# A vision tower on eight cores: the last Mamba unit in three pieces, one convolution later, an early semaphore clear, fillers, and the attention steps of a companion kernel

## The chip, the cores and the metric

One Trainium2 chip, 8 cores, one program on all of them, each core on 8 of the 64 images. Engines of a core: TensorE (PE; its weight loads are listed as PEld), VectorE (DVE), ScalarE (ACT), GpSimd (POOL), SyncE (SP), each with a queue of its own that runs in order. The metric is device time in microseconds of the slowest core; the cores do not exchange data, so it is the slowest core's own chain that counts.

## The reference, cut to what matters

Everything is float32; a token row has D = 192 numbers, an image has 36 tokens, a core holds 8 images = 288 tokens.

```
h = tokenizer(x)                                  # stem conv, offset conv, deformable conv: 64 x 36 x 192
h = h + mamba_both_ways(layernorm(h))             # below
h = h + ffn_block(layernorm(h))                   # masked 12-head attention or a mixing branch, then an MLP
h = h + rotary_attention(layernorm(h))            # q, k, v; q and k turned by cos/sin; softmax; projection
h = h + experts(layernorm(h))                     # top-2 of 8 experts plus a shared one

def mamba(h):                                     # run forward and on the flipped sequence, halves averaged
    u, z = split(h @ in_w.T)
    u = silu(conv_b + causal_depthwise_conv4(u))  # d_inner 384 = 3 tiles of 128
    dt, B, C = split(u @ xproj_w.T)               # 12 + 16 + 16
    delta = softplus(dt @ dt_w.T + dt_b)
    for state s in 16:   hs = exp(delta*A[s]) * hs + delta*u*B[s];   y += hs * C[s]
    return ((y + u*D) * silu(z)) @ out_w.T
```

## The kernel before

The program runs stage after stage on the same 288 tokens: tokenizer (to about 86 us), Mamba, a layer norm called `fln`, the first attention `fat` inside the block `ffn`, its MLP, a layer norm `aln`, the rotary attention (`rot`, then `aat`), and the experts. The residual sits in `R` (three tiles of 96 tokens). Between two stages that share memory `give_back` puts an all-engine barrier, a clear of the stage's semaphores on POOL and a second barrier (line 163).

**Mamba.** The 384 channels are 3 tiles of 128, so one plane is 128 x 864. The 32 units n are 16 states by two directions. Per unit ACT makes the decays `hs = exp(delta*a)` (three instructions, line 1192), POOL `bu = du*B` (line 1262), DVE the scan over `hs` and `bu` (line 1305), then the product with C (line 1313, `prod`; every third unit on POOL as `prod_p`), and PE adds the product to the sum `ps_y` by an identity matmul of 512 and 352 columns (line 1074, functions `add`, `total`, `total_pooled`). Units whose product is DVE's are `own`. There are two buffers of `hs` and two of `prod`: the decays of unit n wait for the product (or scan) of unit n-2, and the product of an own unit waits until PE has added the own unit two before it. `skips` adds u*D to the same sum. The second direction needs its three convolutions (`other_conv(0..2)`, line 1008, 8 matmuls each) out of PE, copied by ACT (`copy_conv`, line 1144); after decays(6) ACT takes one SiLU over all three (line 1226, between two table loads) and goes on with decays(7). After the last unit DVE makes y tile by tile (line 1359): tile 0 waits until PE has added the first 512 columns of unit 31 (`half_summed`), tiles 1 and 2 until it has added all. PE multiplies each tile of y with the output projection (line 1123), DVE adds the result to `R` (line 1363), and `give_back` follows.

**fln.** PE starts with 24 warm-up passes (line 141), then transposes the normalised tiles (line 792); DVE makes statistics and scaled tiles.

**Attention** (`attention`, used for `fat` and `aat`). Four pairs of images p = 0..3. Per pair: PE scores (lines 1468, 1469; they need the masked keys `kb`, line 1427, made by DVE and in `aat` partly by POOL), DVE maximum and subtraction (`center`, lines 1576 and 1580), ACT exp (line 1541), PE transposes (`turn`, 1494), ACT copy (1552), PE weighting (`weigh`, 1509), DVE normalisation (1588, 1592), PE transposes back. The values are made by PE in two halves (`values`, 1480 and 1482), copied by ACT (1545) and spread by DMAs (1443): per half three transfers on ACT's queue and three on SP's. PE begins an attention with `wait_all(pe, after["banks"])`, values(0), warm-up passes, scores(0). In `aat` the banks are those of the rotary stage just before it: that wait is for all 4 plain copies and all 4 sine products (`sin_done`), although values(0) writes into a bank of an early one. DVE's masked keys of `aat` follow the last sine product.

The order on each engine is the order in which the code is written.

Of the kernel before, what the change touches and what calls it, by code (L numbers as in the profile page):

```python
# [83 lines left out]
XP = B_ROW + 2 * N_STATE  # L84
FAR = 1e30
RING = 4
HS_RING = 2
# [786 lines left out]
def mamba(nc, weights, R, ident, bcD, later_weights, diags, taken):  # L874
# [7 lines left out]
    with ExitStack() as ctx:  # L882
        m = Mem(nc, ctx, "mb", taken)
        featT = m.sb("feat", [DH, 2, TOK])
# [23 lines left out]
        S, UNITS = N_STATE, 2 * N_STATE  # L908
        EXP_LN = "natural_log_exp_and_others"
        pooled = [n for n in range(UNITS - POOL_LAG) if n % 3 == 1]  # L910
# [10 lines left out]
        decay_done, bu_done, scan_done, c_done, sum_done = m.sems("decay_done bu_done scan_done c_done sum_done")  # L921
        half_summed, gated, out_mm, out_added = m.sems("half_summed gated out_mm out_added")
        cp_done, sum_p_done = m.sems("cp_done sum_p_done")
        row_mm, row_copied = m.sems("row_mm row_copied")

        def flat(t):
# [73 lines left out]
        def _(pe):  # L1000
# [70 lines left out]
            def add(x, n):  # L1071
                for at in range(0, YCOLS, BANK):
                    at_cols = slice(at, min(at + BANK, YCOLS))
                    last = pe.matmul(ps_y[:, at_cols], ident[:], flat(x)[:, at_cols], start=n == 0, stop=n == UNITS - 1)  # L1074
                    if n == UNITS - 1 and at == 0:
                        last.then_inc(half_summed, 1)
                return last
# [25 lines left out]
            gates()  # L1103
            for k in range(DT):
                other_conv(k)
            for n in range(UNITS):
                if n - POOL_LAG in pooled:
                    total_pooled(n - POOL_LAG)
                if n in own:
                    total(n)  # L1110
                if n == 0:
                    skips(0)
                if n == 6:
                    xproj(1)
                if n == 8:
                    dt_(1)
                if n == 11:
                    skips(1)
            pe.wait_ge(*W_out.ready)
            for k in range(DT):  # L1120
                pe.wait_ge(gated, k + 1)
                for t in range(TILES):
                    last = pe.matmul(out_banks[t][0:TP, 0:D], y[:, k, t * TP:(t + 1) * TP], W_out["w"][:, k, :],
                                     start=k == 0, stop=k == DT - 1)
                    if k == DT - 1:
                        last.then_inc(out_mm, 1)

        @run_on(nc.scalar)
        def _(act):
# [85 lines left out]
            for n in range(UNITS):  # L1215
# [3 lines left out]
                if n == 0:  # L1219
                    copy_gates()  # L1220
                if 2 <= n < 2 + DT:
                    copy_conv(n - 2)
                if n == 6:
# [44 lines left out]
        def _(dve):  # L1268
# [38 lines left out]
            def times_c(n):  # L1307
# [3 lines left out]
                if i >= 2:  # L1311
                    dve.wait_ge(sum_done, i - 1)
                dve.tensor_tensor(prod[i % 2][:], hs[n % HS_RING][:, 0:YCOLS].rearrange("p (k t) -> p k t", t=TOK),  # L1313
                                  c_row[n % ROW_RING][:].unsqueeze(1).to_broadcast([P, DT, TOK]), ALU.mult).then_inc(c_done, 1)

            def own_conv(k):

# [26 lines left out]
            for n in range(UNITS):  # L1344
                scan(n)
                if n in own:
                    times_c(n)
                if n == 8:
                    dt_rows(1)
                if n == 13:  # L1350
                    other_steps()
            dve.wait_ge(sum_p_done, len(pooled))
            dve.wait_ge(z_done, 1)
            for k in range(DT):
                if k == 0:
                    dve.wait_ge(half_summed, 1)
                else:
                    dve.wait_ge(sum_done, len(own))
                dve.tensor_tensor(y[:, k, :], ps_y[:, k * TOK:(k + 1) * TOK], z_gate[:, k, :], ALU.mult).then_inc(gated, 1)
# [26 lines left out]
def attention(nc, ctx, tag, ident, kmask, vals, k, q, featT, w_v, rows, ctxT, after, extras, dve_masks, pool_masks, then_dve, then_sync, first_fill, tail):  # L1386
# [8 lines left out]
    with ExitStack() as bank_ctx:  # L1395
# [41 lines left out]

        def spread_values(queue, half, i):

            queue.wait_ge(v_copied, half + 1)  # L1440
            at = 4 * half + i
            for r in range(H3):
                queue.dma_start(vals.spread[r * POS:(r + 1) * POS, at:at + 3:2, r].rearrange("t i g x -> t i (g x)"),  # L1443
                                vals.plain[i * ROW_B:i * ROW_B + POS, 2 * half:2 * half + 2, r].rearrange(
                                    "t p g x -> t p (g x)")).then_inc(v_in[half], 16)

        @run_on(nc.sync)
        def _(sp):
            sp.wait_ge(vals.set_up, 2)
            for half in range(2):  # L1450
                if half == 1 and then_sync:
                    then_sync(sp)
                spread_values(sp, half, 0)

# [83 lines left out]
        def _(act):  # L1538
# [16 lines left out]
            def copy_c(p, u):  # L1555
# [5 lines left out]
                last.then_inc(c_copied, 1)  # L1561

            act.wait_ge(vals.set_up, 2)
            wait_all(act, after["values"])
            copy_values(0)
            spread_values(act, 0, 1)
            skewed([exps, copy_p, None, copy_c], [(0, lambda: copy_values(1)), (1, lambda: spread_values(act, 1, 1))])
            tail_act(act)
# [339 lines left out]
def rotary_attention(nc, ctx, weights, R, ident, norm, vals, values_free, next_norm):  # L1908
# [68 lines left out]
    def project_tail(banks, copied, sub_done, p_copied, cx_done):  # L1977
# [39 lines left out]
        def tail_dve(dve):  # L2017
# [20 lines left out]
        {"mask": kmask.ready, "k": ([(turned[0], 1)], [(turned[1], 1)]), "q": [(turned[2], 1), (turned[3], 1)],  # L2038
         "banks": [(copied, 4), (sin_done, 4)], "values": values_free},
        None, [(0, 0), (1, 0), (1, 1), (1, 2), (1, 3)], [(0, 1), (0, 2), (0, 3)], None, None, 5, project_tail)  # L2040
# [420 lines left out]
```

## Time and profile before

| | us |
|---|---|
| median of 3 runs (lowest, highest) | 329.67 (329.66, 334.87) |
| the profiled execution, its own time | 331.01 |
| span of its slowest core (core 0) | 329.7 |
| spans of cores 1 to 7 | 328.9, 327.9, 325.2, 326.7, 327.8, 327.1, 328.2 |
| core 0, busy: PE, DVE, ACT, POOL | 280.0, 234.5, 159.0, 108.2 |
| core 0, mean granted TensorE clock | 0.947 of full |

How to read it: busy shares are averages over stages with different limits, so each edit is read in its own stage: which wait ends last there. A row of a timeline has its start in us from the span's start, its length, the engine, the line, the operation, what it writes and reads, a count, and in brackets how long the engine sat idle before it and what ended that. The granted clock of a stretch is a mean of two levels, 1.00 (2.4 GHz) and 0.50 (1.2 GHz).

### The profile page before, as it was taken

Reading aid. Unit: us, or ns where it says so; the run is one execution under the profiler, and the core shown is the slowest. Engines: PE = TensorE matmul, PEld = TensorE weight load, DVE = VectorE, ACT = ScalarE, POOL = GpSimd, SP = SyncE. Lnnn points to the kernel's source line nnn. Section 1 sums busy time; section 2 is a strip of 40 time slices with the busy share of each in tenths; the row PEclk is TensorE's granted clock in tenths of the full one; section 3 lists DMA queues with packets and bytes.
Section 4 is the critical chain, followed back from the end, with each engine's and each line's share of the span. In section 5 each row is a group of like instructions: output and inputs, shape, how many; then the busy total and the mean of one; then the engine's idle time right before and its main releaser. Section 6 shows DMA issues by size and latency. Waiting matters only on the chain. (4 is left out here: it accounts for less than half of the span.)

```text
span 329.7 us, 4958 instructions; the slowest of 8 cores (325.2 to 329.7 us)
## 1 busy us (share of the span) xinstructions
PE 280.0 (85%) x1810; PEld 199.4 (60%) x1810; DVE 234.5 (71%) x402; ACT 159.0 (48%) x320; POOL 108.2 (33%) x81
## 2 busy tenths in 40 slices
PE   8998769799899998777655687979898989899997
PEld 7456659688756753443222247658877567677665
DVE  0759999692568879999999984275816586469651
ACT  1859986700177667754444531545262146342120
POOL 1000000000025999959999912512300460000000
PEclk9959979989995699997999997999999999999999
DMA  6856950000004998496995000010000010000000
GB/s 141 209 96 164 229 141 29 26 27 2 0 0 67 205 231 215 118 202 152 197 248 128 0 0 0 0 21 13 0 3 0 0 22 10 0 1 2 0 0 27
DMA packets 19367, 24.11 MB, mean 73 GB/s; under 512 B 6567, under 2 KB 16062, under 8 KB 19216
## 3 DMA queue, kind: packets, MB, share of 16 engines
q1 hardware_dynamic: 18336, 23.58, 31.2%
q10 hardware_dynamic: 1008, 0.24, 0.4%
q8 instruction: 14, 0.23, 0.3%
q14 instruction: 9, 0.07, 0.1%
HBM read 23.00 MB, written 0.33 MB: 71 GB/s over the span
## 5 line engine op out<-in xcount | busy, mean ns | idle before, releaser
L1262 POOL TENSOR_TENSOR mb_bu<-mb_du,mb_b_row 128x864 f32<-128x864 f32 x31 | 61.6, 2020 | 3.9 <-DVE mb_du L1288 3.9
L1074 PE MATMUL mb_ps_y<-mb_prod,ident 128*128 128x512 f32 (+1 forms) x88 | 38.5, 564 | 21.5 <-DVE mb_prod L1313 21.3
L1305 DVE TENSOR_TENSOR_SCAN mb_hs<-mb_hs,mb_bu 128x864 f32<-128x864 f32 x22 | 42.9, 1948 | 1.0 <-ACT mb_hs L1192 1.0
L1074 PEld LDWEIGHTS mb_ps_y<-mb_prod,ident 128*128 128x128 f32 x88 | 15.7, 195 | 43.1 <-DVE mb_prod L1313 31.7
L432 PE MATMUL tok_ring<-tok_wts,tok_stem_pt 120*32 120x432 f32 (+1 forms) x240 | 37.0, 580 | 2.3 <-DVE tok_wts L669 2.3
L433 PE MATMUL tok_ring<-tok_wts,tok_stem_pt 120*32 120x144 f32 (+1 forms) x240 | 34.8, 305 | 0.0
L1192 ACT ACTIVATE mb_hs<-mb_free,mb_a_neg 128x288 f32<-128x288 f32 x48 | 20.1, 472 | 23.9 <-DVE mb_prod L1313 20.9
L801 POOL TENSOR_TENSOR R<-R,mb_x 96x576 f32<-96x576 f32 x1 | 1.4, 1402 | 89.5 <-ACT mb_x L781 89.5
L433 PEld LDWEIGHTS tok_ring<-tok_wts,tok_stem_pt 120*32 120x32 f32 (+1 forms) x240 | 28.0, 118 | 3.5
L669 DVE TENSOR_TENSOR tok_wts<-tok_wts,tok_coords_b 120x2880 f32<-120x2880 f32 (+3 forms) x12 | 25.9, 2159 | 0.4
L1192 ACT ACTIVATE mb_hs<-mb_delta,mb_a_neg 128x288 f32<-128x288 f32 x48 | 21.6, 492 | 8.4 <-DVE mb_prod L1313 6.5
L1313 DVE TENSOR_TENSOR mb_prod<-mb_hs,mb_c_row 128x864 f32<-128x864 f32 x22 | 23.3, 1057 | 3.1 <-PE mb_ps_y L1074 2.4
L2108 PE MATMUL exp_ps<-ahead_eln_feat,w_exp_w 96*128 96x288 f32 x96 | 24.7, 411 | 0.2 <-DVE exp_hh L2259 0.2
L544 ACT ACTIVATE tok_wts<-tok_coords_b,tok_pix_xy 120x576 f32<-120x576 f32 x35 | 24.8, 771 | 0.0
L2108 PEld LDWEIGHTS exp_ps<-ahead_eln_feat,w_exp_w 96*128 96x128 f32 x96 | 17.8, 190 | 6.4 <-issue 1.2
L1248 POOL TENSOR_TENSOR mb_prod_p<-mb_kept,mb_c_row 128x864 f32<-128x864 f32 x10 | 20.2, 2023 | 1.0 <-DVE mb_kept L1305 1.0
L1305 DVE TENSOR_TENSOR_SCAN mb_kept<-mb_hs,mb_bu 128x864 f32<-128x864 f32 x10 | 19.5, 1948 | 1.3 <-ACT mb_hs L1192 1.3
L432 PEld LDWEIGHTS tok_ring<-tok_wts,tok_stem_pt 120*32 120x32 f32 (+1 forms) x240 | 15.8, 114 | 3.1 <-DVE tok_wts L669 3.1
L665 DVE TENSOR_SCALAR tok_wts<-tok_wts 120x2880 f32<-120x2880 f32 (+3 forms) x12 | 13.8, 1153 | 4.4 <-ACT tok_wts L544 4.4
L1074 PE MATMUL mb_ps_y<-mb_prod_p,ident 128*128 128x512 f32 (+1 forms) x40 | 16.2, 528 | 0.0
L2187 ACT ACTIVATE exp_h<-exp_ps,w_exp_b 128x288 f32<-128x288 f32 (+1 forms) x14 | 6.2, 496 | 16.9 <-PE exp_ps L2108 16.9
L551 ACT ACTIVATE tok_sampled<-tok_ring 128x432 f32<-128x432 f32 x8 | 4.2, 525 | 19.4 <-PE tok_ring L433 19.4
(414 smaller groups left out, 584.2 us busy)
## 6 DMA issues: line engine op xcount, KB each, us to landing
mb_c_row<-bc_scratch SPq DMA_DIRECT2D x31, 144.0 KB, 7.6
mb_b_row<-bc_scratch SPq DMA_DIRECT2D x30, 144.0 KB, 7.7
tok_coords_b<-offset_scratch SPq DMA_DIRECT2D x7, 540.0 KB, 8.1
w_exp_w<-in_e_w SPq DMA_DIRECT2D x6, 384.0 KB
tok_w_dcn<-in_dcn_w SPq DMA_DIRECT2D x1, 1152.0 KB, 8.8
w_mlp_w<-in_ffn_w SPq DMA_DIRECT2D x2, 576.0 KB
tok_patches<-in_patches SPq DMA_DIRECT2D x6, 168.0 KB, 4.2
w_inp_w<-in_in_w SPq DMA_DIRECT2D x1, 576.0 KB
```

What stands on the lines that cost most here:

```text
L432: pe.matmul(out[c * QUAD:(c + 1) * QUAD, 0:MAIN], lhs, w[0:rows, k, 0:MAIN], start=k == 0, stop=k == KT - 1)
L433: last = pe.matmul(out[CHUNKS * QUAD:P, c * REST:(c + 1) * REST], lhs, w[0:rows, k, MAIN:SMP], start=False, stop=k == KT - 1 and c == CHUN ...
L544: last = act.activation(y.rearrange("p (h s) -> p h s", h=2) if n == 0 else y, src, ACT.Abs, bias=pix_xy[:, 1 + k:2 + k])
L665: dve.tensor_scalar(y[:, a:b, :], y[:, a:b, :], 1.0, 1.0, ALU.min, ALU.subtract).then_inc(haty_done, 1)
L669: dve.tensor_tensor(w, w, coords_b[:, n, 1, :].unsqueeze(1).to_broadcast([PT, b - a, SMP]), ALU.mult).then_inc(wts_done, 1)
L1074: last = pe.matmul(ps_y[:, at_cols], ident[:], flat(x)[:, at_cols], start=n == 0, stop=n == UNITS - 1)
L1192: last = act.activation(hs[n % HS_RING][:, k * TOK:(k + 1) * TOK], (delta, delta1)[d][:, k, :], ACT.Exp, scale=a_neg[:, k, s:s + 1])
L1248: pool.tensor_tensor(prod_p[i % 2][:], kept[i % 2][:], c_row[n % ROW_RING][:].unsqueeze(1).to_broadcast([P, DT, TOK]), ALU.mult).then_inc( ...
L1262: pool.tensor_tensor(bu[n % RING][:], du[d][:], b_row[n % ROW_RING][:].unsqueeze(1).to_broadcast([P, DT, TOK]), ALU.mult).then_inc(bu_done, 1)
L1305: dve.tensor_tensor_scan(o, a, x, 0.0, ALU.mult, ALU.add).then_inc(scan_done, 1)
L1313: dve.tensor_tensor(prod[i % 2][:], hs[n % HS_RING][:, 0:YCOLS].rearrange("p (k t) -> p k t", t=TOK), c_row[n % ROW_RING][:].unsqueeze(1). ...
L2108: last = pe.matmul(bank[g][0:rows(q), 0:TOK], lhs, featT[:, h, :], start=h == 0, stop=h == 1)
```

## The change

1. In Mamba `other_conv(2)` moves on PE from before total(0) to after total(2), and `copy_conv(2)` on ACT from after decays(4) to after decays(5).
2. Unit 31's product is three instructions of one tile each, with a semaphore after each (`last_c`); PE adds them tile by tile, in four matmuls; y of tile 0 waits for PE's second tile (its 64 columns in the first bank finish that bank), tiles 1 and 2 for the third.
3. The tokenizer's semaphores are cleared by POOL at Mamba's start; the barrier at its end clears Mamba's alone.
4. After the output projection PE runs `warm_up(pe, halves[1], ident, 3)`, three products of the identity.
5. In both attentions ACT loads the exponential's table ahead of the value copy, and two of each half's six spread DMAs are ACT's and four SP's (three and three before).
6. In `aat` the wait on the banks is for two plain copies and two sine products.

```diff
-        m = Mem(nc, ctx, "mb", taken)
+        m = Mem(nc, ctx, "mb")
...
+        nc.clear_and_free_semaphores(taken)
...
             def add(x, n):
...
-                    last = pe.matmul(ps_y[:, at_cols], ident[:], flat(x)[:, at_cols], start=n == 0, stop=n == UNITS - 1)
-                    if n == UNITS - 1 and at == 0:
-                        last.then_inc(half_summed, 1)
+                    last = pe.matmul(ps_y[:, at_cols], ident[:], flat(x)[:, at_cols], start=n == 0, stop=False)
...
-            for k in range(DT):
-                other_conv(k)
-            for n in range(UNITS):
+            other_conv(0)
+            other_conv(1)
+            for n in range(UNITS - 1):
...
+                if n == 2:
+                    other_conv(2)
...
+            for k in range(DT):
+                pe.wait_ge(last_c, k + 1)
+                for a, b in pieces(k):
+                    last = pe.matmul(ps_y[:, a:b], ident[:], flat(prod[own.index(UNITS - 1) % 2])[:, a:b], start=False,
+                                     stop=b == BANK or b == YCOLS)
+                last.then_inc(last_sum, 1)
             pe.wait_ge(*W_out.ready)
...
+            warm_up(pe, halves[1], ident, 3)
...
-                if 2 <= n < 2 + DT:
-                    copy_conv(n - 2)
+                if n in (2, 3, 5):
+                    copy_conv((2, 3, 5).index(n))
...
+            def last_times_c():
...
+                for k in range(DT):
+                    dve.tensor_tensor(prod[i % 2][:, k, :], hs[n % HS_RING][:, k * TOK:(k + 1) * TOK], c_row[n % ROW_RING][:],
+                                      ALU.mult).then_inc(last_c, 1)
...
-                if k == 0:
-                    dve.wait_ge(half_summed, 1)
-                else:
-                    dve.wait_ge(sum_done, len(own))
+                dve.wait_ge(last_sum, min(k + 2, DT))
...
-                spread_values(sp, half, 0)
+                spread_values(sp, half, [(0, 0), (1, 0), (2, 0), (0, 1)])
...
+            act.preload_act_table_set(EXP_LN)
             act.wait_ge(vals.set_up, 2)
             wait_all(act, after["values"])
             copy_values(0)
-            spread_values(act, 0, 1)
+            spread_values(act, 0, [(1, 1), (2, 1)])
...
-         "banks": [(copied, 4), (sin_done, 4)], "values": values_free},
+         "banks": [(copied, 2), (sin_done, 2)], "values": values_free},
```

PE in Mamba before, from the third convolution (line 1008) through total(0), the skips (1068) and total(2):

```order
L1008 MATMUL mb_free<-mb_u_pre,diag_taps 128x288
L1008 MATMUL mb_free<-mb_u_pre,diag_taps 128x8x35
L1008 MATMUL mb_free<-mb_u_pre,diag_taps 128x8x34
L1008 MATMUL mb_free<-mb_u_pre,diag_taps 128x8x33
L1074 MATMUL mb_ps_y<-mb_prod,ident 128x512
L1074 MATMUL mb_ps_y<-mb_prod,ident 128x352
L1068 MATMUL mb_ps_y<-mb_u,diag_skip 128x288
L1068 MATMUL mb_ps_y<-mb_u,diag_skip 128x224
L1068 MATMUL mb_ps_y<-mb_u,diag_skip 128x64
L1068 MATMUL mb_ps_y<-mb_u,diag_skip 128x288
L1074 MATMUL mb_ps_y<-mb_prod,ident 128x512
L1074 MATMUL mb_ps_y<-mb_prod,ident 128x352
```

The same place in the changed program (its lines are one higher):

```order
L1075 MATMUL mb_ps_y<-mb_prod,ident 128x512
L1075 MATMUL mb_ps_y<-mb_prod,ident 128x352
L1069 MATMUL mb_ps_y<-mb_u,diag_skip 128x288
L1069 MATMUL mb_ps_y<-mb_u,diag_skip 128x224
L1069 MATMUL mb_ps_y<-mb_u,diag_skip 128x64
L1069 MATMUL mb_ps_y<-mb_u,diag_skip 128x288
L1075 MATMUL mb_ps_y<-mb_prod,ident 128x512
L1075 MATMUL mb_ps_y<-mb_prod,ident 128x352
L1009 MATMUL mb_free<-mb_u_pre,diag_taps 128x288
L1009 MATMUL mb_free<-mb_u_pre,diag_taps 128x8x35
L1009 MATMUL mb_free<-mb_u_pre,diag_taps 128x8x34
L1009 MATMUL mb_free<-mb_u_pre,diag_taps 128x8x33
```

The third convolution has moved behind total(0), the four skips and total(2).

ACT at the start of `aat` before, from the rotary stage's four copies (`rot_plain`) through the value copy, the spread DMAs and the first exp (`aat_prob`):

```order
L1954 ACTIVATE rot_plain<-rot_ps 96x288 x4
L1545 ACTIVATE val_plain<-aat_ps_v 100x24x16
L1443 DMA val_spread<-val_plain 36x2x68 x3
L1541 ACT_TABLE_LOAD
L1541 ACTIVATE aat_prob<-aat_prob 100x432
L1545 ACTIVATE val_plain<-aat_ps_v 100x24x16
```

and in the changed program:

```order
L1974 ACTIVATE rot_plain<-rot_ps 96x288 x4
L1582 ACT_TABLE_LOAD
L1564 ACTIVATE val_plain<-aat_ps_v 100x24x16
L1462 DMA val_spread<-val_plain 36x2x68 x2
L1560 ACTIVATE aat_prob<-aat_prob 100x432
L1564 ACTIVATE val_plain<-aat_ps_v 100x24x16
```

The table load now stands ahead of the value copy, and one DMA fewer stands between that copy and the first exp; `fat` has the same rows.

## Rows read from the trace of the kernel before

**Rows 1.** Timeline of VectorE, core 0, Mamba's first units.

```profile
117.87 1.06 DVE L1313 TENSOR_TENSOR mb_prod<-mb_hs,mb_c_row 128x864 f32<-128x864 f32 x1 [2.41 <-PE mb_ps_y L1074]
...
127.11 1.96 DVE L1305 TENSOR_TENSOR_SCAN mb_kept<-mb_hs,mb_bu 128x864 f32<-128x864 f32 x1 [0.41 <-ACT mb_hs L1192]
```

**Rows 2.** Timeline of ScalarE, core 0, same stretch.

```profile
114.46 0.50 ACT L1144 ACTIVATE mb_u<-mb_free,w_scn_cols 128x288 f32<-128x288 f32 x1 [1.17 <-PE mb_free L1008]
...
116.32 0.50 ACT L1144 ACTIVATE mb_u<-mb_free,w_scn_cols 128x288 f32<-128x288 f32 x1
...
120.83 1.35 ACT L1192 ACTIVATE mb_hs<-mb_delta,mb_a_neg 128x288 f32<-128x288 f32 x3 [0.51 <-DVE mb_kept L1305]
```

**Rows 3.** Timeline of TensorE, core 0: total(2) and total(3); Mamba's last unit; the fln stage.

```profile
119.14 3.06 PE L1074 MATMUL mb_ps_y<-mb_prod,ident 128*128 128x512 f32 x8
...
195.09 1.68 PE L1074 MATMUL mb_ps_y<-mb_prod,ident 128*128 128x512 f32 x4
...
202.11 4.50 PE L141 MATMUL fln_ps_t<-ident 128*96 128x128 f32 x24 [2.06 <-PEq L164]
```

**Rows 4.** Timeline of VectorE, core 0, end of Mamba and start of fln.

```profile
196.31 1.31 DVE L1359 TENSOR_TENSOR mb_y<-mb_ps_y,mb_z_gate 128x288 f32<-128x288 f32 x3 [1.32 <-PE mb_ps_y L1074]
...
202.11 0.88 DVE L738 BATCH_NORM_STATS2 fln_stats<-R 96x6 f32<-96x192 f32 x3 [1.67 <-PEq L164]
```

**Rows 5.** Line 163 on core 0 (the barrier's clear): count, duration min/median/max in ns, starts.

```profile
L163 POOLq EVENT_SEMAPHORE_RANGE_CLEAR  x2: 308/351/394, 200.8 to 201.4; - x2
```

**Rows 6.** Core 0 by stretches: us, busy PE, PEld, DVE, ACT, POOL, granted clock, DMA share, GB/s.

```profile
202.10:206.00 3.90, 3.89 (x20) 3.90 (x21) 2.87 (x13) 1.47 (x2) 2.42 (x5) 0.56 0.00 0
```

**Rows 7.** Timeline of TensorE, core 0, from the tokenizer's end to Mamba's layer norm.

```profile
86.11 2.83 PE L141 MATMUL mln_ps_t<-ident 128*96 128x128 f32 x24 [0.83 <-PEq L713]
```

**Rows 8.** Timeline of TensorE's weight loads, core 0: fln's transposes.

```profile
206.34 0.57 PEld L792 LDWEIGHTS fln_ps_t<-ident,fln_x 96*96 96x96 f32 x6
```

**Rows 9.** Core 2: fln's statistics and transposes, `fat`'s first and last maximum, and a stretch as in rows 6.

```profile
198.37 0.88 DVE L738 BATCH_NORM_STATS2 fln_stats<-R 96x6 f32<-96x192 f32 x3 [1.67 <-PEq L164]
...
201.57 0.50 PEld L792 LDWEIGHTS fln_ps_t<-ident,fln_x 96*96 96x96 f32 x6 [0.58 <-DVE fln_x L751]
...
211.38 0.61 DVE L1576 TENSOR_REDUCE fat_top<-fat_ps_s 100x12 f32<-100x432 f32 x1 [2.75 <-PE fat_ps_s L1469]
...
222.04 0.61 DVE L1576 TENSOR_REDUCE fat_top<-fat_ps_s 100x12 f32<-100x432 f32 x1 [0.83 <-PE fat_ps_s L1469]
...
215.00:222.00 7.00, 6.78 (x45) 4.83 (x46) 3.33 (x10) 2.46 (x6) 2.69 (x3) 0.51 0.08 17
```

**Rows 10.** Timeline of `fat`, core 0: ScalarE, its DMA queue, and VectorE.

```profile
215.07 3.05 ACTq L1443 DMA_DIRECT2D val_spread<-val_plain  x3
218.15 1.28 ACT L1541 ACT_TABLE_LOAD   x1 [3.12 <-issue]
...
216.22 0.61 DVE L1576 TENSOR_REDUCE fat_top<-fat_ps_s 100x12 f32<-100x432 f32 x1 [2.75 <-PE fat_ps_s L1469]
...
221.54 0.61 DVE L1576 TENSOR_REDUCE fat_top<-fat_ps_s 100x12 f32<-100x432 f32 x1
...
223.09 0.23 DVE L1588 RECIPROCAL fat_rden<-fat_ps_c 100x12 f32<-100x12 f32 x1 [0.30 <-PE fat_ps_c L1510]
...
223.84 0.61 DVE L1576 TENSOR_REDUCE fat_top<-fat_ps_s 100x12 f32<-100x432 f32 x1
```

**Rows 11.** Timeline of `aat`, core 0: TensorE, VectorE, GpSimd.

```profile
262.46 0.35 PE L1480 MATMUL aat_ps_v<-w_rot_w,ahead_aln_feat 96*64 96x192 f32 x1 [0.64 <-DVE rot_sin L1964]
...
266.20 0.61 DVE L1576 TENSOR_REDUCE aat_top<-aat_ps_s 100x12 f32<-100x432 f32 x1 [0.78 <-PE aat_ps_s L1469]
...
267.37 1.53 DVE L1427 TENSOR_TENSOR aat_kb<-rot_k,w_msk_k 96x432 f32<-96x432 f32 x1
268.82 0.59 DVE L1576 TENSOR_REDUCE aat_top<-aat_ps_s 100x12 f32<-100x432 f32 x1
...
267.03 1.40 POOL L2046 TENSOR_TENSOR R<-R,w_prj_b 96x576 f32<-96x576 f32 x1
```

## The prediction on record

> **What bounds the kernel now.** I read the spans of the cores first: core 0 is the slowest, and since the cores exchange nothing, its chain is what counts. Then the page's view in 40 slices, where VectorE is full through the whole of Mamba and no engine is full after it, then the timelines stage by stage. Three things are to be seen. In Mamba VectorE goes from one scan or product to the next, so that only a wait of VectorE's matters there: it has one of 2.41 us before the product of unit 3, put down to PE, and one of 0.41 us before scan(7), put down to ACT [rows 1]. Between Mamba and fln all engines stand in a barrier of some 1.7 us [rows 4], and after it core 0's TensorE has a granted clock of 0.56, so mostly its lower level, 1.2 GHz [rows 6]. In the attentions engines hand one pair of images to the next, and each wait has to be followed [rows 10, 11].
>
> The sum is made against the profiled execution, 331.01 us with a span of 329.7; 1.3 us lie around the span and are not touched. The median of the runs shown, 329.67, is 1.34 below that execution, and I take the differences over to it unchanged. A measurement of this kernel can tell about 2% from no change, 6.6 us.
>
> **One convolution later.** ACT copies the second convolution at 114.46 and the third at 116.32 [rows 2], so the third holds PE for 1.86 us, and total(0), for which prod(3) waits, stands right behind it. With it out of the way prod(3) starts at 117.87 - 1.86 = 116.01. That is the gain, if it lasts. But the SiLU of the second direction needs all three convolutions, sits on ACT between decays(6) and decays(7), and scan(7) already waits for those decays [rows 1]. PE after the edit: total(2) starts at 119.14 - 1.86 = 117.28 (nothing else of PE's was ahead of it), takes half of 3.06 [rows 3], so 1.53, and the convolution its 1.86: 120.67. The copy stands on ACT ahead of decays(6) and takes some 0.45 (its row says 0.50, the pipeline takes a little back): decays(6) can start at 121.12, where it started at 120.83 before [rows 2]. From there to scan(7) everything is one queue of ACT's (decays, table, SiLU, table, decays) with an unchanged length, so scan(7) comes 0.29 later, and all that follows it on a full VectorE too. The gained 1.86 turns into waits before scan(6) and scan(7). I take +0.29. The other end is that the copy is early enough and decays(6) waits for scan(4) alone: then -1.86.
>
> **The last unit by tiles.** y of tile 0 starts at 196.31 after 1.32 of waiting for PE [rows 4], and PE is in its sums without a gap from 195.09 on, 1.68 us for four matmuls [rows 3]. Three smaller products make the first tile ready sooner, but PE comes to it no sooner; and tile 0 now waits for one matmul more, the 64 columns that finish the first bank. I take +0.15 for it, from 1.68/4 = 0.42 for a matmul of 432 columns on average, scaled down to 64 and doubled for the fixed part; the ends are -0.3 (if PE's first tile is really ahead) and +0.42.
>
> **Barrier, clear and fillers.** Two range clears start at 200.8 and 201.4 and take 0.31 and 0.39 [rows 5]; with its drain one is worth between 0.35 and 0.6, and I take 0.55. The clear that moves to Mamba's start stands on POOL ahead of two memsets needed some microseconds later, so it costs nothing there; if that cover were gone it would cost the same 0.55. The fillers are three products, six passes; 24 such passes take 2.83 at full clock [rows 7], so 0.71. PE was done 2.06 before the next stage [rows 3], VectorE 1.67 [rows 4], so PE had 0.39 to spare: the barrier now waits 0.71 - 0.39 = 0.32 for PE. Together with the 0.15 above: +0.15 + 0.32 - 0.55 = -0.08.
>
> **What the fillers may buy.** On core 0 fln's 24 warm-up passes take 4.50 at a clock of 0.56 [rows 3, 6], and the transposes start at 206.34 [rows 8], 4.23 after the statistics. On core 2 the same distance is 201.57 - 198.37 = 3.20, and there PE waits for the normalised tiles [rows 9]. So the low clock costs 1.03. What decides? Idle time of 0.83 at the tokenizer's end was followed by 24 passes in 2.83, at full clock [rows 7]; idle time of 2.06 was followed by the low clock on core 0 and not on core 2. The fillers cut the idle time to about 1.0 to 1.1, nearer to the first. I take -1.03; the other end is 0.
>
> **First attention.** ACT's three DMA issues take 3.05 and the table load 1.28 behind them [rows 10], so exp(0) waits for ACT and not for VectorE's subtraction. One issue fewer and the early load bring it about 2 us forward. But center(2) at 221.54 starts without a wait, VectorE being busy with router sums till then [rows 10]; it stays. What is left is the wait of 0.30 before the normalisation of pair 0 and about 0.1 of handing on to center(3) at 223.84: -0.40. Ends: 0, and -2.0 if the order of VectorE were to matter less than I think. The fourth DMA on SP's queue comes at most one issue later (about 1.0 from 3.05/3), and weigh(0), the only one to wait for it, has been brought forward by no more than that.
>
> **Rotary attention.** values(0) starts after 0.64 of waiting for the last sine product [rows 11]; without that, PE's values, warm-up and scores(0) come 0.64 sooner, and center(0), which waited 0.78 for them, so far too: 265.56. VectorE's next masked keys then are issued at about 266.7 instead of 267.37. This matters beyond 0.64: before, that instruction took 1.53, where others of its kind take about 0.6, since it ran beside POOL's addition to R, 267.03 to 268.43, and ended only after it [rows 11]. Issued at 266.7, it is waiting while POOL is still in its last masked keys (to about 267.07) and should get its turn then, before the addition: done at 267.53, so center(1) at about 267.5 instead of 268.82. I take -1.3 for center(1) and, one behind the other, exp(1), weigh(0), center(3) and the rest of the stage. POOL's addition is delayed by half a microsecond, which nobody needs for 10 us. Ends: 0, if the addition wins, and -1.35.
>
> The Trainium skill says (SBUF — State Buffer, Who interferes with whom) that a VectorE instruction with two SBUF inputs and a GpSimd one that reads SBUF exclude each other for a whole instruction, and that the order of issue decides who blocks. By that rule the instruction that queues first goes first, as I take it; the row of 1.53 beside 1.40 agrees with the exclusion, and no row here shows this very pair in the other order.
>
> **Sum.** +0.29 - 0.08 - 1.03 - 0.40 - 1.30 = -2.52, so the profiled execution would come to 328.5 and the median to 327.1, 0.8% below: no difference that 2% can tell.
>
> **The rivals.**
> - *The convolution pays.* Against it is scan(7)'s wait for ACT [rows 1], for it that my margin is only 0.29 us. If decays(6) goes right behind scan(4), the term is -1.86 instead of +0.29: 327.1 - 2.15 = 325.0.
> - *The other kind of core.* On core 2 the clock stayed full in fln and fell in `fat` instead: 0.51 from 215 to 222 [rows 9]; first to last maximum 222.04 - 211.38 = 10.66 against 223.84 - 216.22 = 7.62 on core 0 [rows 10], 3.04 more. PE's idle time there is the wait for the late exp(0), which the edit fills. If the slowest core is of this kind, it gives 3.04 + 0.40 + 1.30 + 0.08 - 0.29 = 4.5 back, and the next slowest decides: about 325.3.
> - *The port goes to POOL.* Then the rotary attention gives nothing: 327.1 + 1.3 = 328.4. For it: 0.3 us of margin only, on inferred POOL ends.
> - *The fillers do not hold the clock.* Against: the tokenizer's end. 327.1 + 1.03 = 328.1.
> - *The clock falls in the first attention of the slowest core, slower side.* The mechanism is core 2's, placed on core 0: with ACT ahead, PE finishes its pairs in a rush and then waits for center(2), which has not moved, so idle time is shifted rather than removed. It decides from the point where that wait is as long as core 2's was before. Price 3.04: 327.1 + 3.0 = 330.1, slower than before. For it: core 2, which kept the clock in fln, lost it in `fat`; against it: PE's work between is the same and less spread. The Trainium skill (TensorE: Matmul & The Clock Gate, What's actually happening) has the gate follow how busy PE has been of late, observed from a point that does not start with the kernel, so that the same program can lose the clock at different places; cores 0 and 2 here agree with that.
>
> **How the numbers follow.** My sum 0.45; the convolution pays 0.12; the other kind of core 0.10; port to POOL 0.13; fillers without effect 0.10; the clock falls on core 0 0.10. The range from 324.8 to 329.3 holds all but the last and a little at either end. Faster by over 2% (under 323.1) needs two lucky cases at once: 0.04. Slower by over 2% (over 336.3) needs something I have not seen: 0.02. Within: 0.94.
>
> **What would show it.** prod(3) with a wait of about 0.6 and scan(6) and scan(7) with waits of some 2 us between them in all, scan(7) 127.40 - 116.01 = 11.4 after prod(3), where it was 127.11 - 117.87 = 9.24; one range clear at the barrier; 24 passes of fln in about 2.8 and transposes 3.2 after the statistics; center(0) to center(3) of `fat` 7.2; the fourth masked keys of `aat` short and POOL's addition behind it. The prediction is wrong if scan(7) stays 9.2 after an earlier prod(3), if fln's clock stays low, or if a granted clock of 0.5 shows in `fat` on the slowest core.

## The result, and the profile after

The changed kernel took 327.50 us (median of 6 runs, 326.67 to 329.57) against 330.47 for the kernel before (6 runs): a ratio on record of 0.9932, 95% interval 0.9909 to 0.9956, or some 2.2 us of gain; the two medians lie 3.0 apart, and I go by the ratio. The forecast was 2.5 us less, 0.8%. In the profiles of e5 to e12 some cores, in e6 all eight, had a granted clock of 0.81 for about half of the span; such cores are left out of the readings of single cores unless a sentence says otherwise.

The spans of the cores in the profiled execution after (329.57 us, the slowest of the six) show that the change did more than the time tells:

```profile
core 0: 323.0 us, clock 0.968
core 1: 321.5 us, clock 0.973
core 2: 321.4 us, clock 0.977
core 3: 324.2 us, clock 0.958
core 4: 328.3 us, clock 0.948
core 5: 327.0 us, clock 0.953
core 6: 323.1 us, clock 0.958
core 7: 318.4 us, clock 0.979
```

Six cores end between 318.4 and 324.2, where all eight ended between 325.2 and 329.7 before; two others set the time. Counted from the tokenizer's end, all eight took 243.4 to 244.3 before; now six take 236.8 to 240.6, and cores 4 and 5 take 243.8 and 243.7. I read core 3 first, which like core 0 of the kernel before had its clock at the lower level for some 13.6 us around the start of Mamba's scans. VectorE there, scan(0), prod(3), scan(6) and scan(7), which answer to [rows 1]:

```profile
102.28 1.97 DVE L1315 TENSOR_TENSOR_SCAN mb_hs<-mb_hs,mb_bu 128x864 f32<-128x864 f32 x1 [0.97 <-ACT mb_hs L1202]
...
113.56 1.06 DVE L1323 TENSOR_TENSOR mb_prod<-mb_hs,mb_c_row 128x864 f32<-128x864 f32 x1 [0.59 <-PE mb_ps_y L1075]
...
120.12 1.97 DVE L1315 TENSOR_TENSOR_SCAN mb_hs<-mb_hs,mb_bu 128x864 f32<-128x864 f32 x1 [0.69 <-ACT mb_hs L1202]
...
125.02 1.96 DVE L1315 TENSOR_TENSOR_SCAN mb_kept<-mb_hs,mb_bu 128x864 f32<-128x864 f32 x1 [1.84 <-ACT mb_hs L1202]
```

The wait for PE has gone from 2.41 to 0.59, and two waits for ACT have come: prod(3) to scan(7) takes 11.46 instead of 9.24. ScalarE on the same core shows why: the copy of the third convolution (line 1154) waits 2.34 and stands ahead of decays(6).

```profile
118.34 0.50 ACT L1154 ACTIVATE mb_u<-mb_free,w_scn_cols 128x288 f32<-128x288 f32 x1 [2.34 <-PE mb_free L1009]
118.74 1.34 ACT L1202 ACTIVATE mb_hs<-mb_delta,mb_a_neg 128x288 f32<-128x288 f32 x3
```

The end of Mamba and fln on core 3, VectorE and TensorE, answer to [rows 3, 4, 8]; the stretch answers to [rows 6], the clear to [rows 5]:

```profile
189.85 1.95 DVE L1315 TENSOR_TENSOR_SCAN mb_hs<-mb_hs,mb_bu 128x864 f32<-128x864 f32 x1
...
194.33 1.26 DVE L1378 TENSOR_TENSOR mb_y<-mb_ps_y,mb_z_gate 128x288 f32<-128x288 f32 x3 [1.30 <-PE mb_ps_y L1125]
...
199.88 0.88 DVE L739 BATCH_NORM_STATS2 fln_stats<-R 96x6 f32<-96x192 f32 x3 [1.43 <-PEq L165]
...
197.90 0.83 PE L142 MATMUL mb_hs<-ident 128*128 128x128 f32 x6
199.89 2.83 PE L142 MATMUL fln_ps_t<-ident 128*96 128x128 f32 x24 [1.15 <-PEq L165]
203.09 0.70 PE L793 MATMUL fln_ps_t<-ident,fln_x 96*96 96x96 f32 x6 [0.37 <-DVE fln_x L752]
...
199.80:203.10 3.30, 2.85 (x25) 2.66 (x25) 2.87 (x13) 1.49 (x2) 2.44 (x5) 1.00 0.00 0
...
L164 POOLq EVENT_SEMAPHORE_RANGE_CLEAR  x1: 395/395/395, 199.1 to 199.1; - x1
```

One clear is left, VectorE stands 1.43 in the barrier instead of 1.67, fln's 24 passes take 2.83 at the full clock instead of 4.50, and the transposes come 203.09 - 199.88 = 3.2 after the statistics, on this core and on all the others.

In `fat` and `aat` on core 3, VectorE and GpSimd, answering to [rows 10, 11]; in `fat` no core's clock falls any more:

```profile
212.89 0.61 DVE L1596 TENSOR_REDUCE fat_top<-fat_ps_s 100x12 f32<-100x432 f32 x1 [2.75 <-PE fat_ps_s L1488]
...
218.09 0.60 DVE L1596 TENSOR_REDUCE fat_top<-fat_ps_s 100x12 f32<-100x432 f32 x1
...
219.78 0.60 DVE L1596 TENSOR_REDUCE fat_top<-fat_ps_s 100x12 f32<-100x432 f32 x1
...
261.48 0.61 DVE L1596 TENSOR_REDUCE aat_top<-aat_ps_s 100x12 f32<-100x432 f32 x1
...
262.64 0.85 DVE L1446 TENSOR_TENSOR aat_kb<-rot_k,w_msk_k 96x432 f32<-96x432 f32 x1
263.42 0.59 DVE L1596 TENSOR_REDUCE aat_top<-aat_ps_s 100x12 f32<-100x432 f32 x1
...
262.99 1.77 POOL L2066 TENSOR_TENSOR R<-R,w_prj_b 96x576 f32<-96x576 f32 x1
```

First to last maximum of `fat` is 6.89, where it was 7.62 and on core 2 10.66. In `aat` the masked keys take 0.85 and POOL's addition 1.77: where the keys waited for the addition, the addition now waits for the keys.

What sets the time of this execution is a stage that the change doesn't touch (in the other five, which have no trace, the slowest core ends at 325.3 to 326.9, and what sets theirs is not known). On core 4 the clock fell behind the rotary attention and stayed low for ten microseconds (stretches of core 4, then the same stretch of core 3):

```profile
268.00:276.80 8.80, 7.17 (x76) 5.95 (x75) 6.28 (x27) 4.84 (x17) 0.00 (x0) 1.00 0.01 3
276.90:287.10 10.20, 10.20 (x38) 7.83 (x38) 0.63 (x4) 2.69 (x6) 0.00 (x0) 0.50 0.00 0
...
276.90:287.10 10.20, 10.07 (x59) 8.12 (x60) 3.96 (x17) 3.92 (x10) 0.00 (x0) 1.00 0.00 0
```

Core 4 got through 38 matmuls where core 3 got through 59. From the first addition to `R` behind `aat` to the end, cores 4 and 5 take 56.4 and 56.3 us, the six others 51.4 to 51.5; on the kernel before all eight took 51.4 to 51.5.

### The profile page after: what moved, and what is told of

Its sections match the earlier page's. It is cut to its first block and busy times, and to the rows that moved or that the text cites. A ratio compares the mean times of both kernels' runs of the same rounds, so it can differ in the third digit from the quotient of the medians.

```text
span 328.3 us, 4980 instructions; the slowest of 8 cores (318.4 to 328.3 us)
## 1 busy us (share of the span) xinstructions
PE 280.6 (85%) x1820; PEld 201.2 (61%) x1820; DVE 233.6 (71%) x404; ACT 159.2 (48%) x320; POOL 108.4 (33%) x81
## 5 line engine op out<-in xcount | busy, mean ns | idle before, releaser
L1075 PE MATMUL mb_ps_y<-mb_prod,ident 128*128 128x512 f32 (+1 forms) x84 | 36.9, 566 | 22.1 <-DVE mb_prod L1323 22.1
L433 PE MATMUL tok_ring<-tok_wts,tok_stem_pt 120*32 120x432 f32 (+1 forms) x240 | 35.3, 557 | 2.3 <-DVE tok_wts L670 2.3
L434 PE MATMUL tok_ring<-tok_wts,tok_stem_pt 120*32 120x144 f32 (+1 forms) x240 | 33.2, 296 | 0.0
L434 PEld LDWEIGHTS tok_ring<-tok_wts,tok_stem_pt 120*32 120x32 f32 (+1 forms) x240 | 27.0, 114 | 2.9
L1323 DVE TENSOR_TENSOR mb_prod<-mb_hs,mb_c_row 128x864 f32<-128x864 f32 x21 | 22.2, 1057 | 1.7 <-issue 1.0
L433 PEld LDWEIGHTS tok_ring<-tok_wts,tok_stem_pt 120*32 120x32 f32 (+1 forms) x240 | 15.3, 111 | 3.1 <-DVE tok_wts L670 3.1
L666 DVE TENSOR_SCALAR tok_wts<-tok_wts 120x2880 f32<-120x2880 f32 (+3 forms) x12 | 13.8, 1154 | 4.3 <-ACT tok_wts L545 4.3
L2279 DVE SCALAR_TENSOR_TENSOR exp_hh<-exp_ps,w_exp_b,exp_h 128x288 f32<-128x288 f32 (+1 forms) x14 | 6.6, 512 | 11.9 <-PE exp_ps L2128 11.8
```

Of the source, the lines that this page charges most:

```text
L433: pe.matmul(out[c * QUAD:(c + 1) * QUAD, 0:MAIN], lhs, w[0:rows, k, 0:MAIN], start=k == 0, stop=k == KT - 1)
L434: last = pe.matmul(out[CHUNKS * QUAD:P, c * REST:(c + 1) * REST], lhs, w[0:rows, k, MAIN:SMP], start=False, stop=k == KT - 1 and c == CHUN ...
L666: dve.tensor_scalar(y[:, a:b, :], y[:, a:b, :], 1.0, 1.0, ALU.min, ALU.subtract).then_inc(haty_done, 1)
```

## The experiments

All are the changed kernel with one thing altered, unless said otherwise. A single stage mostly repeats on all cores with the same clock there to within a few hundredths of a microsecond (exceptions are named), so distances inside a stage are read from one profile. Only e5, the combined versions and the repeat were run often enough to be timed.

**The convolution back in its old place** (e1), and **right behind total(0)** (e5):

```diff
 e1:         other_conv(1)
+            other_conv(2)
...
-                if n == 2:
-                    other_conv(2)
...
-                if n in (2, 3, 5):
-                    copy_conv((2, 3, 5).index(n))
+                if 2 <= n < 2 + DT:
+                    copy_conv(n - 2)
 e5:
-                if n == 2:
+                if n == 0:
                     other_conv(2)
-                if n == 0:
                     skips(0)
```

> The changed kernel with the third convolution back in its old place on PE and its copy back on ACT. Theory (moving it costs time where the clock is low in Mamba's start): on cores where the granted clock is at its lower level for some 10 us there, scan(0) to scan(7) comes back from 21.1 to 20.7 us; where it is low for some 13.6 us, from 22.7 to 22.3; where it is never low, 19.0 stays; all later stages are as in the changed kernel. Rival (the move pays, prod(3) waits no more): scan(0) to scan(7) grows by 1.2 to 1.9 us on the cores with the low clock.

> The changed kernel with the third convolution on PE right behind total(0), ahead of the skips and total(2); its copy on ScalarE stays behind decays(5). Theory (the 0.35 us lost is only that the convolution comes behind the skips and total(2), 3.1 us late, and its copy holds decays(6)): scan(0) to scan(7) falls from 21.1 to 19.0 to 19.5 us on cores whose clock is low for some 10 us, and from 22.7 to about 20.5 where it is low for some 13.6; the median falls by 1 to 2 us against the changed kernel's, ratio to before 0.987 to 0.990. Rival (something else, such as the rows of C that arrive by DMA, is next): scan(0) to scan(7) stays above 20.5 on all cores with a low clock.

VectorE of core 1 in e1 and of core 7 in e5, both with a low clock for some 13.6 us there: scan(0), prod(3), scan(7).

```profile
102.41 1.97 DVE L1314 TENSOR_TENSOR_SCAN mb_hs<-mb_hs,mb_bu 128x864 f32<-128x864 f32 x1 [0.97 <-ACT mb_hs L1201]
...
115.55 1.06 DVE L1322 TENSOR_TENSOR mb_prod<-mb_hs,mb_c_row 128x864 f32<-128x864 f32 x1 [2.46 <-PE mb_ps_y L1075]
...
124.79 1.96 DVE L1314 TENSOR_TENSOR_SCAN mb_kept<-mb_hs,mb_bu 128x864 f32<-128x864 f32 x1 [0.41 <-ACT mb_hs L1201]
```

```profile
104.74 1.97 DVE L1314 TENSOR_TENSOR_SCAN mb_hs<-mb_hs,mb_bu 128x864 f32<-128x864 f32 x1 [0.97 <-ACT mb_hs L1201]
...
116.01 1.06 DVE L1322 TENSOR_TENSOR mb_prod<-mb_hs,mb_c_row 128x864 f32<-128x864 f32 x1 [0.56 <-PE mb_ps_y L1075]
...
125.25 1.96 DVE L1314 TENSOR_TENSOR_SCAN mb_kept<-mb_hs,mb_bu 128x864 f32<-128x864 f32 x1 [0.33 <-ACT mb_hs L1201]
```

Scan(0) to scan(7) is 22.74 in the changed kernel, 22.38 with the convolution back, 20.51 with it right behind total(0). On cores with some 10 us of low clock the three are 21.07, 20.72 and 19.01; on cores whose clock did not fall there it is 19.01 in the changed kernel, too, as on core 1 of the kernel before. (Core 2 of the changed kernel took 19.90 at full clock: VectorE waits there 0.18 for a row of C that comes by DMA, and 1.07 ahead of prod(6) with no releaser named.) So the move costs 0.35 where the clock falls and nothing where it doesn't, and what it was after, 1.7 to 1.9 us, is there once the convolution goes only behind total(0) and not behind the skips and total(2). Both theories held, for e5 in its distances; e5's own time said little (ratio 0.9973, interval 0.9807 to 1.0139).

**Fillers and the clear.** e2 takes the fillers out; e6 takes them out with the convolution in its old place; e11 keeps them and puts the tokenizer's clear back at the barrier.

```diff
 e2, e6:
-            warm_up(pe, halves[1], ident, 3)
 e11:
-        m = Mem(nc, ctx, "mb")
+        m = Mem(nc, ctx, "mb", taken)
...
-        nc.clear_and_free_semaphores(taken)
```

> The changed kernel without the six filler passes after the output projection. Theory (they keep TensorE's clock up through the barrier and cost the barrier some 0.3 us): from the end of the last addition to R to fln's statistics 1.43 goes to 1.1 us, and on some of the cores statistics to transposes goes from 3.20 to 4.23, with a granted clock of 0.50 there. Rival (one range clear fewer is what keeps the clock, the idle time being shorter): 3.20 on all eight cores, and the fillers cost 0.3 us for nothing.

> The changed kernel without fillers and with the third convolution in its old place, so that the cores reach the barrier as in the kernel before. Theory (fillers hold the clock): some cores, above all those whose clock was low for 13.6 us in Mamba's start, show 0.50 in fln and 4.23 from statistics to transposes, as cores 0, 4 and 5 of the kernel before. Rival (the shorter barrier is enough): 3.20 on all eight.

> The changed kernel with the tokenizer's semaphores cleared at the barrier behind Mamba again. Theory (a clear costs 0.49 there, and the fillers alone also hold the clock): last addition to R to fln's statistics 1.92 instead of 1.43, statistics to transposes 3.20 on all cores. Rival (only the shorter barrier holds the clock): 4.23 on some cores.

Core 1 of e2: the barrier is 1.18, TensorE idles 1.57 and the 24 passes still take 2.83. The third line is the barrier of core 3 in e11.

```profile
199.90 0.88 DVE L739 BATCH_NORM_STATS2 fln_stats<-R 96x6 f32<-96x192 f32 x3 [1.18 <-PEq L165]
...
199.90 2.83 PE L142 MATMUL fln_ps_t<-ident 128*96 128x128 f32 x24 [1.57 <-PEq L165]
...
199.56 0.88 DVE L739 BATCH_NORM_STATS2 fln_stats<-R 96x6 f32<-96x192 f32 x3 [1.92 <-PEq L165]
```

Statistics to transposes was 3.20 on all eight cores of e2 and, in e10 below, on the six cores that count. (e6 shows 3.20 on all eight as well, but with its 24 passes at a clock of 0.81, so it adds nothing.) My theory, that the fillers hold the clock, falls: with the shorter barrier they are not needed, and they cost 1.43 - 1.18 = 0.25. In e11 the barrier was 1.92, so a clear is worth 0.49; four cores kept 3.20 there, with the fillers and the longer barrier. Three of its other four showed 3.96 to 4.07, but these are among the cores left out, so they prove nothing. What is shown is that without fillers and with the early clear 14 cores out of 14 kept the clock, where 4 out of 8 did before. Whether fillers alone would have been enough stays open, and so does whether the clock needs either: no run of the changed kernel leaves out both, and the other edits in Mamba come ahead of this barrier too.

**ScalarE's order in the attentions back** (e3: table load behind the DMA issues, three DMAs on each queue) and **the wait on the banks back** (e4: `(copied, 4), (sin_done, 4)`).

> The changed kernel with ScalarE's order in both attentions as before: the table load behind the DMA issues, three spread DMAs on each queue. Theory (the late first exponential is what leaves TensorE idle in the first attention, and the wait on the banks is what counts in the rotary one): in the first attention, first maximum to last maximum goes from 6.89 to 7.62 on cores that keep the clock and to about 10.6 on those that lose it, and some lose it; in the rotary attention, first maximum to second stays at 1.95, and first to last goes up by no more than 0.3 from 6.26. Rival (the clock falls in the first attention only because it stayed up in fln, not for the idle time): it does not matter which order, no core loses it; and in the rotary attention the gain comes from the early exponential, so that first to last goes up by 0.6 or more.

> The changed kernel with the rotary attention waiting again for all four copies and all four sine products. Theory (the masked keys of VectorE lose their turn at the port to POOL's addition to R): first product of the rotary stage to values(0) goes from 6.24 to 6.92, the fourth masked keys take about 1.5 instead of 0.86, POOL's addition 1.40 instead of 1.78, and the last maximum comes 1.34 later, counted from the stage's first product. Rival (the wait was hidden, the early table load gives the gain): the last maximum comes no more than 0.5 later.

In e3, `fat`'s first to last maximum is 7.49 to 7.63 on six cores; on cores 2 and 6 the clock fell again (core 2's first and last maximum, and the stretch):

```profile
214.41 0.61 DVE L1595 TENSOR_REDUCE fat_top<-fat_ps_s 100x12 f32<-100x432 f32 x1 [2.75 <-PE fat_ps_s L1488]
...
224.98 0.61 DVE L1595 TENSOR_REDUCE fat_top<-fat_ps_s 100x12 f32<-100x432 f32 x1 [0.84 <-PE fat_ps_s L1488]
...
218.45:228.60 10.15, 10.15 (x74) 7.78 (x72) 5.54 (x18) 3.35 (x9) 2.69 (x3) 0.50 0.06 12
```

That is 10.57, though fln kept its clock on these cores, as it had on core 2 before [rows 9]. With ScalarE's old order the clock fell in `fat` on 5 of 8 cores before and 2 of 8 in e3, with the new one on none of 60 in the other versions. So in these runs the loss came only with the old order and its late exponential, and not on every core that has it; the new order gives 0.60 to 0.74 on a core that keeps the clock and 3.7 on one that doesn't. In `aat` first to second maximum stayed at 1.94, first to last grew by 0.34, close to the theory's 0.3 and away from the rival's 0.6.

In e4 the keys wait for the addition again (core 0, VectorE's fourth masked keys and POOL's addition):

```profile
262.06 1.53 DVE L1446 TENSOR_TENSOR aat_kb<-rot_k,w_msk_k 96x432 f32<-96x432 f32 x1
...
261.72 1.41 POOL L2066 TENSOR_TENSOR R<-R,w_prj_b 96x576 f32<-96x576 f32 x1
```

The keys of 262.06, behind the addition's start at 261.72, end 0.46 after it; the last maximum comes 17.62 after the weight load of the stage's first product instead of 16.25, some 1.37 later. That is the time of the kernel before: from the first maximum to the last e4 takes 6.93 and the kernel before 6.92, so the new order of ScalarE gives nothing in `aat` while the wait is there. With the old order (e3) the last maximum is 0.34 late, so the shorter wait by itself is worth 1.03, and the last 0.34 needs both edits.

**The last unit as before** (e7).

> The changed kernel with Mamba's last unit as in the kernel before (one product, sums in two matmuls, y of tile 0 behind the first bank). Theory (tiles cost one matmul and win nothing): the last scan to y of tile 0 goes from 4.47 back to 4.36, everything else as in the changed kernel. Rival (the tiles win where the sums of the units before are not late): the distance grows.

The last scan to y is 4.36 on cores 0 and 1, where the changed kernel has 4.47 on all eight (on core 3, from the rounded rows, 194.33 - 189.85 = 4.48), so the tiles cost 0.11.

**More warm-up behind the rotary attention** (e8: `warm_up(pe, v1, ident, 2)` ahead of the first two transposes made 5 and 4).

> The changed kernel with 6 and 4 more warm-up passes (instead of 4 and 4, now 10 and 8) ahead of the first two transposes of the layer norm behind the rotary attention. Theory (the clock falls in the experts on some cores because TensorE idles 0.85 and 0.69 us before these transposes): no core shows 0.50 behind the rotary attention, and the first addition to R to the gate's weights is 6.32 on all, the gate to the end 45.1 to 45.2. Rival (it is lost for the low use of the array in the transposes and the gate themselves): one to three cores still show it, with 7.2 to 7.8.

Core 0 of e8, with TensorE's idle time ahead of the two transposes at 0.17 and 0.24, and its clock after them:

```profile
274.51 0.37 PE L849 MATMUL aat_ps_p<-ident,eln_x 96*96 96x96 f32 x2 [0.17 <-DVE eln_x L842]
...
276.04 0.37 PE L849 MATMUL aat_ps_p<-ident,eln_x 96*96 96x96 f32 x2 [0.24 <-DVE eln_x L842]
...
278.00:288.00 10.00, 10.00 (x51) 7.62 (x51) 3.83 (x15) 5.02 (x9) 0.00 (x0) 1.00 0.00 0
```

No core of e8 lost the clock there, nor one of the two versions below that have these passes: 0 of 24. In the ten other traces of this change and its variants it was lost on 20 of 80, and on none of 8 in the kernel before. On the cores not left out it is 0 of 12 against 14 of 56. That speaks for the theory and is not yet a proof: e3, without these passes, has 0 of 8 as well. With ScalarE's old order (the kernel before and e3) it is 0 of 16, with the new one and without the passes 14 of 48. These counts suggest that the new order has a part in it; how is not shown.

**The versions built from this**, timed with the changed kernel on one chip: e9 has the convolution right behind total(0), the last unit as before and the passes of e8; e10 drops the fillers from it; e12 is the changed kernel again.

> The changed kernel with three edits in one: the third convolution right behind total(0), the last unit as in the kernel before, and the six and four warm-up passes more in the layer norm behind the rotary attention. Theory: each edit keeps its own stage's distance, so that scan(0) to scan(7) is 19.0 to 20.5, last scan to y 4.36, first addition to R to the gate 6.32 on all cores; the slowest core ends 1.5 to 2.5 us earlier than the changed kernel's, ratio to before 0.983 to 0.988. Rival (the slowest core is set by the tokenizer's end and the gains fall on other cores): ratio 0.990 to 0.995, as the changed kernel's.

> As the kernel with the three edits, and without the fillers after the output projection. Theory (the fillers are not needed once the barrier has one clear fewer): end of the last addition to R to fln's statistics 1.18 and 3.20 from there to the transposes on all cores, 0.25 us less than with fillers, too little to be told apart by the time. Rival (they are needed at some of the points where the clock can fall): 4.23 on some cores, and 0.3 to 0.8 us more than with fillers.

> The changed kernel once more, on the same chip as the two versions built from it. Theory: ratio to before 0.991 to 0.995; in its trace, cores with a low clock of some 10 us in Mamba's start show 21.1 from scan(0) to scan(7), one to three cores show a low clock in the experts. Rival (the first measurement was of one chip): ratio outside 0.989 to 0.998.

| version | ratio to the kernel before | 95% interval |
|---|---|---|
| e12, the changed kernel | 0.9928 | 0.9887 to 0.9968 |
| e9, three edits | 0.9860 | 0.9828 to 0.9892 |
| e10, and no fillers | 0.9858 | 0.9819 to 0.9897 |

Both beat the kernel before by 1.4% and the changed kernel by 0.7%, some 2.3 us; the intervals of e9 and e12 still touch, so the second step is likely and not settled by the times alone, while its parts are by the distances. With and without fillers can't be told apart, as expected; in e10's trace the barrier was 1.19 and statistics to transposes took 3.20. e12 repeats the first result.

## Why the prediction held, and where it didn't

Point by point, core 3 after against core 0 before:

| step | forecast | found |
|---|---|---|
| the convolution, to scan(7) | +0.29 | +0.40 (e1: +0.36) |
| last unit by tiles | +0.15 | +0.11 |
| fillers and one clear fewer | -0.23 | -0.24 (+0.25 and -0.49) |
| fln's clock | -1.03 | -1.03 |
| first attention | -0.40 | -0.73 |
| rotary attention | -1.30 | -1.38 |
| sum | -2.52 | -2.87 |

From the tokenizer's end to the last instruction that core took 240.6 against 243.6, 3.0 less.

The convolution went as the step said: prod(3) came forward, and the copy of the third convolution ahead of decays(6) took the gain and 0.3 to 0.4 more. The rotary attention came out at about the size forecast: 0.69 of earlier scores, and the rest from the masked keys that now get through ahead of POOL's addition. The Trainium skill's rule of the exclusive pair (SBUF — State Buffer, Who interferes with whom) agrees in both orders: 1.53 beside 1.41 in e4, 0.85 beside 1.77 in the changed kernel. But the step put all 1.30 down to the wait on the banks, and that alone is worth 1.03; the other 0.34 comes only with ScalarE's new order (e3, e4).

Three steps missed. "What the fillers may buy": the size was right and the cause wrong, since e2 and six cores of e10 keep fln's clock without them; the shorter barrier is what these runs share, and that it is the cause is argued, not shown. The first attention was mis-sized, -0.40 for what measured -0.73: center(2), which was to stay, came 0.12 earlier (5.20 behind the first maximum, 5.32 before), and from it to center(3) it is 1.69 instead of 2.30, where I had counted the wait of 0.30 and 0.1 behind it. I had overlooked that center(3) also stood right behind PE's last scores; these ended 0.05 ahead of it on core 0 before and end 0.95 ahead of it on core 3 now:

```profile
223.44 0.35 PE L1468 MATMUL fat_ps_s<-fat_kb,ffn_q 96*64 96x216 f32 x1
...
218.48 0.35 PE L1487 MATMUL fat_ps_s<-fat_kb,ffn_q 96*64 96x216 f32 x1
```

And the sum spoke of one kind of core. The other kind, whose clock fell in `fat`, gained what the rival of that name said: no core loses the clock there now. That the slowest core nevertheless improved by only 2.2 us has, in the profiled execution, a cause I did not have among the rivals: the clock now falls on some cores in the experts, 4.9 us late on cores 4 and 5 and 1.4 to 4.9 in the other versions, where no core of the profile before was late. So the agreement of the time with the sum is in part luck: on six cores the work behind the tokenizer became about 3 us shorter or more, on the two that set the time not at all. My rival on the slower side had a clock that falls in a later stage, but in `fat`, and the shifted idle time that it gave as the mechanism is not seen there: TensorE's idle times ahead of the two transposes are 0.84 and 0.69 on core 0 before and 0.85 and 0.69 on core 4 now. A reading at the head of the prediction bears on it: that no engine is full behind Mamba is wrong, TensorE was busy for 44.3 of the 46 us from 282 to 328 on core 0, which is the stage in which a low clock costs most. Of the others, the convolution did not pay where it was put and does in e5's place, and the port did not go to POOL. On a core that keeps its clock the distances from the last exponential to the first addition to `R` (3.74) and from there to the experts' gate (6.32) are the same before and after, so the work there didn't change. Why the clock is lost there now and was not before is not settled: it may be only when the cores arrive, and one profile of the kernel before doesn't exclude that it loses it too.

## What to carry to other kernels

When one engine hands out several results and one of them is in the way, move it behind the single consumer that waits, not behind everything that can be moved ahead of it: the place right behind total(0) gave 2.1 to 2.2 us more than the place behind the skips and total(2). Short idle times of TensorE are to be counted stage by stage on all cores, since which of them costs the clock differed from core to core here, and with two of the falls gone another one showed. Where all cores end at about the same time, a gain on most of them does not show in the time while one is held back, so read the spans of all before judging a change small.

## What the runs showed that I had not expected

A clock that falls costs very different amounts in different places: up to 1.03 us in fln, about 3 in `fat` (10.57 against 7.49 to 7.63 in e3), 1.4 to 4.9 in the experts, 1.7 to 3.4 in Mamba's start (19.01 against 20.72 and 22.38 from scan(0) to scan(7) in the order of e1 and the kernel before). In Mamba's start it falls on most cores of nearly every version, also of those that beat the changed kernel; with the convolution right behind total(0) the shorter of these falls costs nothing any more on all but one core (19.01; core 5 of e10 takes 19.93).
